# Keys and queries of a gated cross-attention stacked by pairs of heads

**Trace summary.** One profiled execution on the slowest core, in us unless ns is written; L12 is line 12 of the kernel. 1 busy time (PEld: TensorE's weight loads), 2 busy tenths in 40 slices (PEclk: granted clock), 3 DMA queues, 4 the chain that ended last, 5 costly groups with the idle time before them and its releaser, 6 DMA issues. The chain is left out here.

```text
span 1101.2 us, 21140 instructions
## 1 busy us (share of the span) xinstructions
PE 1021.4 (93%) x7428; PEld 684.6 (62%) x7428; DVE 674.9 (61%) x1988; ACT 581.6 (53%) x1096; POOL 719.6 (65%) x999
## 2 busy tenths in 40 slices
PE   2699999999999999999999874999999999999994
PEld 1467777777776777777776643566555655665662
DVE  4578787878778787878878755788822211221221
ACT  0567677777767777776767654766502111111110
POOL 2568788787878788787878743365642556556555
PEclk8899999999999999999999996899999999999998
DMA  6211112021111102121111002131122444665622
GB/s 192 60 55 35 48 44 57 22 62 40 43 39 47 54 23 61 41 51 32 47 54 54 28 2 81 30 84 54 38 78 80 111 91 115 137 118 111 135 60 21
DMA packets 73183, 69.71 MB, mean 63 GB/s; under 512 B 29416, under 2 KB 64128, under 8 KB 73082
## 3 DMA queue, kind: packets, MB, share of 16 engines
q1 hardware_dynamic: 40928, 59.73, 19.5%
q0 software_dynamic: 30720, 7.92, 5.3%
q10 hardware_dynamic: 1434, 0.75, 0.3%
HBM read 43.02 MB, written 26.33 MB: 63 GB/s over the span
## 5 line engine op out<-in xcount | busy, mean ns | idle before, releaser
L671 DVE TENSOR_REDUCE score_max<-max_ring 100x1 f32<-100x361 f32 x512 | 264.2, 527 | 113.8 <-PE max_ring L1016 107.3
L831 ACT ACTIVATE probs<-scores 121x800 f32<-121x800 f32 x189 | 158.2, 837 | 49.7 <-PE scores L1045 48.3
L515 POOL TENSOR_TENSOR q_block_lo<-minus_max_T,half_rows_bf 64x400 bf16<-64x400 bf16 x128 | 109.6, 856 | 95.2 <-ACT minus_max_T L869 87.9
L1016 PE MATMUL max_ring<-k_hi_and_lo,q_block_hi 128*100 128x361 bf16 x512 | 164.6, 326 | 3.0 <-DVE score_max L671 2.7
L1713 POOL DMA_INDIRECT out<-y,output_row x64 | 126.7, 1980 | 26.1 <-issue 26.1
L1797 ACT ACTIVATE expert_silu<-gate_psum 128x500 f32<-128x500 f32 (+1 forms) x48 | 28.1, 585 | 209.9 <-PE up_psum L1750 209.9
L1041 PE MATMUL scores<-q_block_hi,k_hi_and_lo 128*121 128x400 bf16 x378 | 130.5, 345 | 0.0
L1827 DVE TENSOR_TENSOR hidden<-expert_silu,up_psum 128x500 f32<-128x500 f32 (+1 forms) x48 | 32.4, 674 | 154.7 <-ACT expert_silu L1797 154.7
L1045 PE MATMUL scores<-q_block_lo,k_hi_and_ones 128*121 128x400 bf16 x378 | 125.7, 333 | 0.0
L496 POOL TENSOR_TENSOR q_block_hi<-q_hi_twice,pairmask_bf 128x800 bf16<-128x800 bf16 x64 | 95.9, 1519 | 26.8 <-ACT q_hi_twice L816 26.8
L1077 PE MATMUL sum_bank<-probs,v 120*32 120x100 f32 (+1 forms) x3072 | 105.7, 255 | 5.6 <-ACT probs L831 5.3
(11 more groups left out here) (212 smaller groups left out, 1937.0 us busy)
## 6 DMA issues: line engine op xcount, KB each, us to landing
ctx_raw<-in_ctx SPq DMA_DIRECT2D x32, 360.0 KB
expert_rows_weighted<-zeros SPq DMA_DIRECT2D x16, 503.9 KB
rows<-expert_rows_weighted SPq DMA_DIRECT2D x16, 503.9 KB
k_hi_and_ones<-k_hi_and_lo SPq DMA_DIRECT2D x64, 90.2 KB, 2.3
expert_gate<-in_w_gate SPq DMA_DIRECT2D x16, 352.0 KB, 5.9
expert_up<-in_w_up SPq DMA_DIRECT2D x16, 352.0 KB, 8.1
expert_down<-in_w_down SPq DMA_DIRECT2D x16, 256.0 KB, 2.8
x<-in_x SPq DMA_DIRECT2D x8, 400.0 KB
```

The lines of the kernel that those rows point to most:

```text
L515: nc.gpsimd.tensor_tensor(qbl[b % 3][other, k, 4 * c:4 * c + 4, :], mT[other, :].unsqueeze(1).to_broadcast([64, 4, LQ]), m.half_b[other, : ...
L671: nc.vector.reduce_max(mx[b % 2][:, h ^ 4:(h ^ 4) + 1], mring[h % 2][0:LQ, 0:LK], axis=X).then_inc(max_emptied[h % 2], 1)
L831: nc.scalar.activation(probs[u % 2][0:KN[u % KT], :, :].rearrange("p (c h) q -> p c (h q)", c=2), score_banks(b, u)[0:KN[u % KT], :, 0:4 * ...
L1016: nc.tensor.matmul(bank, qbh[b % 3][:, k, j, :], keys, start=not clips, stop=True).then_inc(max_filled[h % 2], 1)
```

**Starting point.**

| what | value |
|---|---|
| time, median of 3 runs | 1104.4 us (1104.33 to 1107.61) |
| the profiled execution's own time, and its span | 1102.89 us, 1101.2 us |
| mean granted clock of the tensor engine, share of full speed | 0.974 |
| tensor engine busy, share of the span | 93% |
| VectorE, ScalarE, GpSimd busy | 61%, 53%, 65% |
| tensor engine busy from 300 to 600 us, granted clock | 299.99 us, 1.00 |
| VectorE, ScalarE, GpSimd busy from 300 to 600 us | 239.07, 219.92, 240.00 us |
| DMA share from 300 to 600 us | 0.17 |
| GpSimd, product for the maxima's rows (64 partitions x 400) | 856 ns each, 128 |
| GpSimd, product for a query block (128 partitions x 800) | 1519 ns each, 64 + 64 |

**Task.**

```python
Qn, Kn = layernorm(Q, g_pre, b_pre), layernorm(K, g_pre, b_pre)
q = (Qn @ Wq.T).reshape(B, LQ, H, DH_Q)
k = (Kn @ Wk.T).reshape(B, LK, H, DH_Q)
v = (V @ Wv.T).reshape(B, LK, H, DH_V)
L = jnp.einsum('bqhd,bkhd->bhqk', q, k) / TEMP
A = jax.nn.softmax(jnp.clip(L, -10000.0, 10000.0), axis=-1)
O = jnp.einsum('bhqk,bkhd->bqhd', A, v).reshape(B, LQ, DIM_O)
O = layernorm(O, g_ln, b_ln)
x = x + jnp.tanh(g_xattn) * (O + gelu(O @ Wo.T))   # then the experts
```

**Modification.** The keys and queries of two heads are stacked over the 128 rows of one tile as (high, low, high, ones) against (high, high, low, maximum), so that one product of 200 columns per pair of heads and key tile holds all terms. The tiles are filled by 24 DMAs per batch from SBUF to SBUF, 12 for k and 12 for q, issued by the sync engine. The products for the maxima read 64 rows of the stacked tiles. GpSimd no longer writes query blocks, but two products of 2 x 200 columns per batch that separate the heads of a pair; ScalarE and VectorE write the high and low parts in one operation where they took two or more. The first Gelu chunks and normalisations at the attention's end are also placed elsewhere. The core of the diff:

```diff
-        ks = several(3, "k_hi_and_lo", [128, HG, LK], BF16)
-        k1 = several(3, "k_hi_and_ones", [128, HG, LK], BF16)
-        qbh = several(3, "q_block_hi", [128, KH, HH, LQ], BF16)
-        qbl = several(3, "q_block_lo", [128, KH, HH, LQ], BF16)
+        kt = several(3, "k_stacked", [128, HP, LK], BF16)
+        qt = several(3, "q_stacked", [128, HP, 2, LQ], BF16)
...
-                    for c in range(2):
-                        sp.dma_start(k1[s][own(c), :, :].rearrange("p (k c) t -> p c k t", c=2)[:, c, :, :],
-                                     ks[s][own(c), :, :].rearrange("p (k c) t -> p c k t", c=2)[:, c, :, :]
-                                     ).then_inc(k1_copied[s], 16)
+                def stack_k(b):
+                    s, w = b % 2, b % 3
+                    wait_emptied(sp, "K1", b)
+                    if b > 2:
+                        sp.wait_ge(scores_done, 6 * (b - 2))
+                    for g in range(4):
+                        part, at, r = slice(32 * g, 32 * g + 32), slice(slot(0, g), HP, 4), g % 2
+                        for src, to in ((kh[s], 0), (kh[s], 64), (kl[s], 96 - 64 * r)):
+                            sp.dma_start(kt[w][to:to + 32, at, :], src[part, :, :]).then_inc(kt_loaded[w], 16)
+                def stack_q(b):
+                    w = b % 3
+                    sp.wait_ge(qd_done, 2 * b + 2)
...
+                        for src, to in ((qd_h, 64 - 64 * r), (qd_h, 96 - 64 * r), (qd_l, 64 * r)):
+                            sp.dma_start(qt[w][to:to + 32, at, :, :], src[part, :, :, :]
+                                         ).then_inc(qt_loaded[w], 16)
...
+                for t in range(-2, B):
+                    if has(t + 4):
+                        sp.wait_ge(norm_done, t + 3)
+                        load_ctx(sp, ins, m, t + 4, t % 2)
+                    if has(t + 2):
+                        stack_q(t + 2)
+                        stack_k(t + 2)
...
-                    for c in range(2):
-                        last = nc.vector.tensor_tensor(
-                            ql[own(c), :, :], bank[own(c), 0:KH * LQ].rearrange("p (k q) -> p k q", k=KH),
-                            qd[own(c), :, c, :], ALU.subtract)
+                    nc.vector.tensor_tensor(ql[:, :, :], bank_of("Q", b)[:, 0:KH * LQ]
+                                            .rearrange("p (k q) -> p k q", k=KH), qh[:, :, :], ALU.subtract
...
                     if h == 0:
-                        pe.wait_ge(qb_done, 2 * b + (2 if clips else 1))
+                        pe.wait_ge(qt_loaded[b % 3], copies(b // 3 + 1))
+                        pe.wait_ge(kt_loaded[b % 3], copies(b // 3 + 1))
...
-                        for c in range(2):
-                            high(c)
-                            last = low(c, slice(0, 128))
+                        for j in range(4):
+                            last = product(j, slice(0, 128), True, True)
```

More of the change, by code:

```diff
@@ L16 @@
 HG = H // 4
+HP = H // 2
 KT = 3
@@ L87, in setup @@
         inside = sb("inside_bound", [1, 1])
-        half = sb("half_rows", [128, 4])
+        quarter = sb("quarter_rows", [128, 4])
         np_ = ctx.enter_context(nc.psum_tensor("row_norm_psum", [128, 512], F32))
@@ L144, in _ @@
             nc.vector.tensor_copy(m.ident_b[:, :], m.ident[:, :])
-            nc.vector.tensor_copy(m.headmask_b[:, :], m.headmask[:, :])
-            for c in range(2):
-                nc.vector.tensor_tensor(m.pairmask_b[:, 4 * c:4 * c + 4], m.headmask[:, 0:4], m.headmask[:, 4:8],
-                                        ALU.add)
-            nc.vector.reduce_sum(half[:, :], m.ident[:, :].rearrange("p (o i) -> p i o", o=2)[:, 0:4, :], axis=X
+            nc.vector.reduce_sum(m.first_or_second[:, :], m.headmask[:, :].rearrange("p (g i) -> p i g", i=2),
+                                 axis=X)
+            nc.vector.reduce_sum(quarter[:, :], m.ident[:, :].rearrange("p (o i) -> p i o", o=4)[:, 0:4, :], axis=X
                                  ).then_inc(zeroed, 1)
             dve.wait_ge(zeroed, 2)
-            nc.vector.tensor_copy(m.half_b[:, :], half[:, :])
+            nc.vector.tensor_copy(m.quarter_b[:, :], quarter[:, :])
             nc.vector.tensor_copy(m.expert_f[:, :], m.expert_u[:, :])
@@ L326, in attention @@
         cT = sb("ctx_over_std_T", [128, KH, LK])
-        qd = sb("q_hi_twice", [128, KH, 2, LQ], BF16)
+        qh = sb("q_hi", [128, KH, LQ], BF16)
         ql = sb("q_lo", [128, KH, LQ], BF16)
-        ks = several(3, "k_hi_and_lo", [128, HG, LK], BF16)
-        k1 = several(3, "k_hi_and_ones", [128, HG, LK], BF16)
+        qd_h = sb("q_hi_of_pairs", [128, KH, 2, LQ], BF16)
+        qd_l = sb("q_lo_of_pairs", [128, KH, 2, LQ], BF16)
+        kh = pair("k_hi", [128, KH, LK], BF16)
+        kl = pair("k_lo", [128, KH, LK], BF16)
+        kt = several(3, "k_stacked", [128, HP, LK], BF16)
+        qt = several(3, "q_stacked", [128, HP, 2, LQ], BF16)
         v = several(3, "v", [128, KT, H, 2 * DH])
-        qbh = several(3, "q_block_hi", [128, KH, HH, LQ], BF16)
-        qbl = several(3, "q_block_lo", [128, KH, HH, LQ], BF16)
         mx = pair("score_max", [LQ, H])
@@ L374, in attention @@
         max_emptied = [sem(f"max_ring_emptied{s}") for s in range(2)]
-        qh_done, qh_twice = sem("qh_done"), sem("qh_twice_done")
-        qb_done = sem("q_block_done")
+        qh_done, qd_done = sem("qh_done"), sem("q_of_pairs_done")
         kh_done = sem("kh_done")
@@ L380, in attention @@
         mneg_cleared = sem("minus_max_spread_cleared")
-        k1_ones = sem("k_ones_set")
-        k1_copied = [sem(f"k_hi_copied{s}") for s in range(3)]
         mrow_done = sem("minus_max_rows_done")
+        qt_cleared, kt_ones = sem("q_stacked_cleared"), sem("k_stacked_ones_set")
+        qt_loaded = [sem(f"q_stacked{s}") for s in range(3)]
+        kt_loaded = [sem(f"k_stacked{s}") for s in range(3)]
         raw_done = sem("raw_scores_done")
@@ L422, in score_banks, with column, slot, place_of @@
             return mbanks if b == B - 1 and u % 2 else scores
-        def own(c):
-            return slice(64 * c, 64 * c + 64)
+        def column(h):
+            return HH * (h // HH) + 4 * (h % 2) + (h % HH) // 2
+        def slot(k, g):
+            return 4 * k + 2 * (g % 2) + g // 2
+        def place_of(h):
+            return 4 * (h // 2 % 2) + 2 * (h // 4) + h % 2
+        def rows_high(r):
+            return slice(64 * (1 - r), 64 * (1 - r) + 64)
+        def rows_low(r):
+            return slice(64 * r, 64 * r + 32)
+        def rows_max(r):
+            return slice(64 * r + 32, 64 * r + 64)
+        def copies(n):
+            return 16 * 12 * n
         def either(eng, program):
@@ new lines, in _ @@
+                sp.wait_ge(kt_ones, 3)
+                sp.wait_ge(qt_cleared, 3)
+                for t in range(-2, B):
[5 more added lines that the diff above has]
+                        stack_k(t + 2)
+                    if t % 2 == 0 and has(t):
+                        zero_rows(t // 2)
+                    if t == B - 2:
@@ L491, in rstd_and_shift @@
                                             ).then_inc(rstd_step, 1)
[L493 to L501, removed]
@@ L503, in q_blocks_low, with q_of_pairs @@
-                def q_blocks_low(b):
-                    wait_emptied(pool, "Q", b)
[L505 to L509, removed]
+                def q_of_pairs(src, dst):
+                    return nc.gpsimd.tensor_tensor(
+                        dst[:, :, :, :], src[:, :, :].unsqueeze(2).to_broadcast([128, KH, 2, LQ]),
+                        m.first_or_second[:, :].unsqueeze(1).unsqueeze(3).to_broadcast([128, KH, 2, LQ]), ALU.mult)
@@ L511, in max_rows, with q_pairs @@
+                def q_pairs(b):
+                    wait_emptied(pool, "Q", b)
+                    if b:
+                        pool.wait_ge(qt_loaded[(b - 1) % 3], copies((b - 1) // 3 + 1))
+                    q_of_pairs(qh, qd_h).then_inc(qd_done, 1)
+                    q_of_pairs(ql, qd_l).then_inc(qd_done, 1)
                 def max_rows(b, k):
                     wait_emptied(pool, f"mT{k}", b)
-                    for c in range(2):
-                        other = own(1 - c)
+                    for r in range(2):
+                        rows = rows_max(r)
@@ L515, in max_rows @@
                         nc.gpsimd.tensor_tensor(
-                            qbl[b % 3][other, k, 4 * c:4 * c + 4, :],
-                            mT[other, :].unsqueeze(1).to_broadcast([64, 4, LQ]),
-                            m.half_b[other, :].unsqueeze(2).to_broadcast([64, 4, LQ]),
+                            qt[b % 3][rows, 4 * k + 2 * r:4 * k + 2 * r + 2, :, :].rearrange("p s i q -> p (s i) q"),
+                            mT[rows, :].unsqueeze(1).to_broadcast([32, 4, LQ]),
+                            m.quarter_b[rows, :].unsqueeze(2).to_broadcast([32, 4, LQ]),
@@ L519, in max_rows @@
                             ALU.mult).then_inc(mrow_done, 1)
```

(125 more changed lines are left out.)

13 lines of the change are left out of this document (removed).

**Predicted.** It took the tensor engine to bound the old kernel, and the copy chain to lengthen each step from 19.1 to about 21.5 us: 31 x 2.4 = 74 us plus some 5 us for filling, 1183 us (1085 to 1255, 8 in 10).

**Effect.** The kernel now needs 28.2% more time.

The changed kernel takes 1415.9 us (median of 4 runs, 1410.3 to 1425.55) against 1104.97 us before: a ratio of 1.282, 95% interval 1.277 to 1.286. It is 311 us slower.

The account below looks back on a forecast made before the run.

Parts of the forecast that it names:

- The gain: Tensor engine, per step: 24 score products of 400 columns become 24 of 200, taking 2.0 us off the step.
- The direction and its mechanism: Head of each step: first product waits for 24 serial copies, so the step grows from 19.1 to about 21.5 us.
- The price of an issue: Sync engine's queue: each new copy estimated at 0.45 us to issue, 24 x 0.45 = 10.8 us per step.
- The head of the chain: From a step's first product: q_lo ends at about 6.7 us, two GpSimd products of 0.86 us each give 8.4.
- Landing: End of the chain in a step: 2.3 us for the copies to land after 10.8 us of issues.
- The sum: Chain of one step, from its first product to the landed copies: 21.5 us, before which the next step can't start.
- the filling of the pipeline: Before the steady steps of the attention: a longer filling, some 5 us once.
- The other side: Issues at only 0.26 us: chain ends after 16.9 us, tensor engine still bounds the step, about 1042 us; faster 0.16.

**Why the prediction was wrong, and where it was right.**

Main cause: the tiles of stacked keys and queries are filled by 24 copies per batch, which one engine issues in its program order at 0.64 us each, and the first product of the next step waits for the last of them. With the copies left out a step, the work of one batch, took 20.13 us in place of 28.65 us. With the same bytes in 12 copies it took 20.13 us as well and the kernel 1153.8 us in place of 1415.9 us: the number of issues is the cost, not the bytes.

Step by step: 19.13 us before; 17.18 us with all of the change except the copies, and with 128 rows for the maxima; 20.13 us when the maxima's products read 64 rows, as the change has it; 26.02 us with the 24 copies put in and the clock held up by products that fill the wait; 28.65 us without these, the change as it is. So, per step: -1.95 us for the products of 200 columns, +2.95 us for 64 rows, +5.9 us for the copies at full clock, +2.6 us for the clock that falls in the wait for them. The shares hold in this order only: in the change as it is the tensor engine waits 3 to 6 us in every step, so of the 2.95 us only what lies in the head of its chain could come back there with 128 rows for the maxima; that was not run.

- *The gain.* The forecast took 2.0 us per step off the tensor engine for half the columns. Right: 1.95 us.
- *The direction and its mechanism.* It said that the gain turns into a wait at the head of each step, since the chain q, GpSimd's pairs, 24 issues, landing is longer than the step. Right: the tensor engine waited 148.5 us in 31 waits for the last copy of k.
- *The price of an issue,* the term that was mis-sized most. It took 0.45 us, between a load's 0.33 and an old copy's 0.63, because the new copies have half as many pieces. The pieces don't count: 0.60 us and 0.04 us to the next, with 64 pieces as with 128, and a few that take longer. 24 issues took 15.9 us in place of 10.8.
- *The head of the chain.* It set 8.4 us to the end of the pairs, at the durations of a kernel at full clock. At full clock that holds (8.2 us with the wait filled). But the wait that it forecast itself drops the granted clock to 0.50 (1.2 GHz), and the tensor engine's work in the head then runs wholly or partly at half speed: 11.3 us in the mean. The step left out what the stall does to the work behind it. The Trainium skill, "TensorE: Matmul & The Clock Gate", section on HAM oscillation, tells of a kernel whose waits for DMA cool the engine again before each stretch of work; the trace agrees, with 0.50 after the waits of 3 to 6 us and 1.00 throughout when products fill them.
- *Landing.* 2.3 us were set; 1.5 us passed from the end of the last issue to the next product. The 2.3 us of the kernel before run from the start of an issue, so the sum held the last issue twice; this error made the forecast longer, against the other two.
- The sum was 8.4 + 10.8 + 2.3 = 21.5 us per step; measured 11.3 + 15.9 + 1.5 = 28.7 us. Over 31 steps the difference makes some 220 us, nearly all of the 233 us by which 1183 us fell short; most of what is left is the filling of the pipeline, 16 us where 5 were set.
- *The other side.* It said that with cheap issues the kernel would end at about 1042 us. It would not: the maxima's products read 64 rows instead of 128, which the forecast passed over because the columns stay 361. With the copies left out the kernel took 1140.8 us, and with half as many 1153.8 us; only with 128 rows as well did it take 1042.7 us. The kernel before took 1206.4 us with nothing changed but 64 rows for the maxima, against 1105.2 us. The engine's next weights are no longer loaded beside such a product: they began 0.28 us after it started, where with 128 rows they began with it. "TensorEngine Tiling (Array Packing)" of the Trainium skill, section Key Properties, says that changing the tiling mode drains the engine; the runs fit this and give a price, 0.19 us per product between products of 128 rows.

That a product over 64 rows is such a change of mode, and that the drain is why it costs that much, is argued from the weight loads and that section of the Trainium skill; the runs show the cost and that the rows bring it.

**What to carry to other kernels.**

Before replacing arithmetic by copies inside SBUF, count the copies, multiply by the issue time of one (0.64 us here on the sync engine, with 64 pieces as with 128), and put the sum into the chain of the engine that issues them and of whoever waits; merge copies before making them smaller. It is the chain that counts, not the load: the sync engine issued these copies for 15.9 us of a step of 28.65 us and was free of them for the rest. Making q and k a step earlier might hide them; that was not run. Where a change makes the tensor engine wait, price its work behind the wait at half its clock, too. Keep the products of a stream on the same number of rows: here a product over half the rows cost 0.19 us more between products over all of them.

**What the runs showed of the hardware that I had not expected.**

- A copy inside SBUF takes the sync engine 0.60 us to issue with 32 partitions and 64 pieces, and 0.61 us with 64 partitions and 128 pieces.
- One product of 64 rows among products of 128 rows costs the tensor engine 0.19 us more than the same product over 128 rows (16 of them: 2.95 and 2.98 us in two pairs of kernels).
- 5.88 us of products that compute nothing, put into a wait, made the kernel 70 us faster (1415.9 to 1345.4 us), because the clock stays at 2.4 GHz.
- ScalarE's activations wait behind the copies it issues itself: 1.87 us before one activation, with two copies ahead of it.
